# Layer 1's gathers spread between the products of gate and weight, its norm one expert earlier, and an empty buffer place of layer 0 counted elsewhere

## The edit

In layer 0 the empty place of the expert's gate (EX_GATE) in the first 16 steps is counted at the first matmul of `level6_y`, ahead of the turned queries, and no longer together with them. In layer 1 the rows are dealt out differently over the slots between the biases and the experts; the gathers issued after the eighth product reach as far as the next chunk's slots between the biases; and the norm of the next chunk moves from the seventh expert (`e == 6`) to the sixth (`e == 5`). The total number of rows and gathers stays 128.

```diff
             def filled(kh, c, f):
 
-                return 1 if has_unit(kh, c) else 1 + {QUERIES: 1, QUERIES_T: 1, VALUES0: 2}.get(f, 0)
+                return 1 if has_unit(kh, c) else 1 + {QUERIES: 1, VALUES0: 2}.get(f, 0)
...
                 for b in range(B):
                     m = pe.transpose(psF[f % 2][:, b * P:(b + 1) * P], src(b), ident[:, :])
-                m.then_inc(s["filled"], filled(kh, c, f))
+                m.then_inc(s["filled"], 1)
...
             def level6_y(kh, c):
                 H = P // 2
+                empty_gate = not has_unit(kh, c + 1)
                 wait(pe, "join_xs", kh, c, 2)
                 pe.nop(nofuse=True)
                 for n in range(2 * B):
                     v, b = n // B, n % B
                     m = pe.matmul(psI[c % 2][0:H, n * H:(n + 1) * H], Xs6[H:P, v, b, :], TT[c % 2][H:P, v, b, H:P], start=True, stop=True)
+                    if n == 0 and empty_gate:
+                        m.then_inc(s["filled"], 1)
                 m.then_inc(s["join_mm"], 1)
...
-BIAS_ROWS = 6
-SLOT_ROWS = ((0, 6, 6, 4, 6, 4, 0, 2), (0, 4, 6, 4, 6, 4, 0, 2), (0, 4, 6, 4, 6, 4, 0, 0), (0,) * E1)
+BIAS_ROWS = (2, 4, 4)
+SLOT_ROWS = ((4, 6, 4, 4, 4, 2, 2, 2), (4, 2, 4, 2, 4, 2, 2, 2), (4, 2, 4, 2, 4, 0, 0, 0), (0,) * E1)
 
 def rows_until(c, e):
 
-    return B * TOPK + sum(sum(SLOT_ROWS[i]) for i in range(c)) + sum(SLOT_ROWS[c][:e]) + BIAS_ROWS * min(c + 1, NC - 1)
+    return B * TOPK + sum(sum(SLOT_ROWS[i]) for i in range(c)) + sum(SLOT_ROWS[c][:e]) + sum(BIAS_ROWS) * min(c + 1, NC - 1)
...
                     weighted(c, e)
                     if e == 3:
                         out_bias(c)
-                    gathers(rows_until(c, e) + RING)
+                    gathers((rows_until(c, e) if e < E1 - 1 or c == NC - 1 else rows_until(c + 1, 0)) + RING)
...
                     if b < B - 1 and c + 1 < NC:
-                        rows(BIAS_ROWS // 3)
+                        rows(BIAS_ROWS[b])
...
                     hidden(c, e)
-                    if e == 6 and c + 1 < NC:
+                    if e == 5 and c + 1 < NC:
                         layernorm(c + 1)
```

## What the kernel has to compute

```python
x = hidden_states
xn = _layernorm(x)
x = x + _L0_attn_ref(xn, ...) + _L0_ffn_ref(xn, ...)     # y[flat_e, p] * topk_w, summed over the 8 choices of a token
xn = _layernorm(x)
x = x + _L1_attn_ref(xn, ...) + _L1_ffn_ref(xn, ...)

def _L1_ffn_ref(x, router_w, w1, w2, w3):
    topk_vals, topk_idx = lax.top_k(xf @ router_w.T, 2)
    topk_weights = softmax(topk_vals)
    gate = silu(einsum('nd,edf->enf', xf, w1))
    value = einsum('nd,edf->enf', xf, w2)
    expert_out = einsum('enf,efd->end', gate * value, w3)
    out = sum(expert_out[topk_idx, tok] * topk_weights[..., None], axis=1)
```

## Baseline

| | before |
|---|---|
| median of three runs | 3254.77 us (3247.52 to 3255.02) |
| the profiled execution | 3266.36 us, span 3264.5 us |
| TensorE busy | 2833.2 us (87%) |
| VectorE busy | 2387.8 us (73%) |
| ScalarE busy | 1764.7 us (54%) |
| GpSimd busy | 1282.7 us (39%) |

### Profiler output for the unedited kernel

One profiled execution on the slowest core, in us unless ns is written; L12 is line 12 of the kernel. 1 busy time (PEld: TensorE's weight loads), 2 busy tenths in 40 slices (PEclk: granted clock), 3 DMA queues, 4 the chain that ended last, 5 costly groups with the idle time before them and its releaser, 6 DMA issues. The chain is left out here.

```text
span 3264.5 us, 129187 instructions
## 1 busy us (share of the span) xinstructions
PE 2833.2 (87%) x52496; PEld 2330.3 (71%) x52496; DVE 2387.8 (73%) x5106; ACT 1764.7 (54%) x5625; POOL 1282.7 (39%) x1156
## 2 busy tenths in 40 slices
PE   2688888888899999999999999999999999657788
PEld 1477677777788878787878787878787878534445
DVE  7477676676777777777787778777777787266775
ACT  1355555555666666666666666666666666311111
POOL 4545455454433333333333433333333333145531
PEclk7799998998999999999999999999999999878888
DMA  4211101010111111111111111111111111432211
GB/s 161 76 43 52 39 20 39 24 38 16 40 32 39 32 39 32 39 32 46 37 42 29 42 29 42 29 42 29 42 29 42 29 42 34 135 134 78 84 58 39
DMA packets 94202, 155.58 MB, mean 48 GB/s; under 512 B 17238, under 2 KB 61829, under 8 KB 92403
## 3 DMA queue, kind: packets, MB, share of 16 engines
q1 hardware_dynamic: 69779, 112.45, 11.7%
q0 software_dynamic: 12288, 24.19, 2.4%
q10 hardware_dynamic: 11520, 10.49, 0.9%
HBM read 115.18 MB, written 41.29 MB: 48 GB/s over the span
## 5 line engine op out<-in xcount | busy, mean ns | idle before, releaser
L1275 DVE SCALAR_TENSOR_TENSOR p_y<-p_xr,p_cw,p_y 128x512 f32<-128x512 f32 x768 | 679.8, 893 | 58.9 <-ACT p_y L1024 40.2
L714 PE MATMUL p_psF<-xnS,p_w_hl 128*128 128x512 f32 x1536 | 450.8, 432 | 26.5 <-PEq L586 21.1
L1082 ACT ACTIVATE p_Xs<-p_psI 128x256 f32<-128x256 f32 (+1 forms) x386 | 160.4, 416 | 575.2 <-PE p_psI L762 448.1
L1501 POOL TENSOR_TENSOR p_E<-p_E,p_sj 128x512 f32<-128x512 f32 x128 | 131.8, 1050 | 797.6 <-DVE p_sj L1302 797.6
L714 PEld LDWEIGHTS p_psF<-xnS,p_w_hl 128*128 128x128 f32 x1536 | 290.9, 203 | 85.8 <-issue 21.5
L771 PE MATMUL p_psI<-p_Xs,p_DTc 32*32 32x32 f32 x16384 | 225.2, 197 | 100.3 <-issue 93.4
L1509 POOL TENSOR_TENSOR p_M<-p_ATc,p_masks 128x512 f32<-128x512 f32 x128 | 172.7, 1354 | 339.5 <-ACT p_ATc L1062 339.5
L1320 DVE TENSOR_TENSOR p_ATP<-p_psF,p_E 128x512 f32<-128x512 f32 x256 | 166.2, 687 | 187.8 <-PE p_psF L749 179.4
L771 PEld LDWEIGHTS p_psI<-p_Xs,p_DTc 32*32 32x32 f32 x16384 | 184.1, 108 | 158.4 <-issue 143.9
L762 PEld LDWEIGHTS p_psI<-p_Dc,p_M 32*32 32x32 f32 x16384 | 177.2, 106 | 140.5 <-issue 133.1
L762 PE MATMUL p_psI<-p_Dc,p_M 32*32 32x32 f32 x16384 | 211.1, 195 | 66.0 <-DVE p_DTc L1338 34.1
(11 more groups left out here) (328 smaller groups left out, 6590.7 us busy)
## 6 DMA issues: line engine op xcount, KB each, us to landing
p_ab<-decays SPq DMA_DIRECT2D x64, 512.0 KB
p_w_raw<-in_w_in SPq DMA_DIRECT2D x17, 768.0 KB
expert_out<-p_ye ACTq DMA_DIRECT2D x80, 128.0 KB
p_wgu<-in_w_gu SPq DMA_DIRECT2D x56, 176.0 KB
expert_in<-p_zero SPq DMA_DIRECT2D x16, 512.0 KB, 8.7
p_xe<-expert_in SPq DMA_DIRECT2D x56, 128.0 KB
p_wd<-in_w_down SPq DMA_DIRECT2D x56, 88.0 KB
p_wout<-in_w_out SPq DMA_DIRECT2D x16, 256.0 KB
```

The lines of the kernel that those rows point to most:

```text
L714: m = pe.matmul(b4(psF[f % 2][:, :]), w_hl[:, wp, kt, ty * P:(ty + 1) * P], xnS[:, xp, kt, :].rearrange("p (b t) -> p b t", b=B)[:, :, c * ...
L1082: act.activation(dst, src, ACT.Copy).then_inc(s["xs" if l < 5 else "join_xs"], 1)
L1275: m = dve.scalar_tensor_tensor(y[:, ty, :, :], xr[:, ty, :, tap:tap + P], cw[:, ty, tap:tap + 1], y[:, ty, :, :], ALU.mult, ALU.add)
```

## Measured

New time over old: 0.983, so faster.

The kernel became faster: 3200.00 us (median, 3192.06 to 3210.29) against 3256.06 us (3247.52 to 3266.65), a ratio of 0.983 with a 95% interval of 0.9809 to 0.985, so 56 us less.

What follows compares the result with a forecast made beforehand. Two stages were taken as bound by engines waiting for one another. Layer 1's 10 + 3 + 6 - 1 = 18 us and layer 0's 4 us led to 3233 us, between 3221 and 3247; chance of faster 0.86.

Steps and rivals of the forecast that it cites:

- the mechanism named first: Layer 1: a product waits in GpSimd's queue behind gathers, eight between chunk 1's first and second product, 9.9 us.
- the price of layer 0's buffer place: First 16 steps of layer 0: TensorE's 5.8 us wait for ScalarE's empty gate place should mostly go, 4 us.
- the norm's move: Layer 1, sixth expert: VectorE works during gathers that held it; about 5 us less in chunks 1 and 2, 3 counted each.
- the gathers' term: Layer 1: gathers issued at the end of the chunk before bring the second product 5 us sooner in each of two chunks.
- the smaller terms: Layer 1: chunk 2 gains some 3 us, without gathers between products and with fewer row sums; chunk 0 gains nothing.
- The way in which it could have ended slower: Chunk-end gathers outlast the weights' arrival, holding three chunks' first products some 4 us each; chunk 0 loses 5 us: 3267 us, chance 0.03.
- The other half: Layer 1, in the slower case: VectorE takes up what the bursts gave; no separate size given.

## Looking back

### Why the gain was more than twice the forecast

The forecast was 3233 us, 22 us less than before: 18 us from layer 1 and 4 us from layer 0. Measured were 56 us less. With layer 1's part of the change alone the kernel took 31.5 us less, with layer 0's part alone 19 us less, so both terms were too small. The direction was right, and so was the mechanism named first, the gathers that stand between two products. Three steps failed: the price of layer 0's buffer place that was counted late (4 us forecast, 19 measured); the norm's move (6 us forecast, 16.3 measured), in which TensorE's clock was put at nothing; and, less, the size of the gathers' term (10 us forecast, 16.3 measured).

A hidden value is VectorE's product for one expert, eight in each of the four chunks of layer 1. "Between the chunks" is the stretch from a chunk's eighth hidden value to the next chunk's first, "inside" the time from the first to the eighth.

1. **Missing: TensorE's clock between the chunks.** The forecast gave the norm's move 6 us, for VectorE's order alone. With the norm put back at the seventh expert and all else changed, chunks 0 to 2 took 255.8 us instead of 239.5: the move is worth 16.3 us there. 4.0 us of them lie inside the chunks. The other 12.3 us lie between the chunks, where VectorE's norm isn't, and 10.1 us of these are TensorE's busy time, though it runs no more matmuls there (97 a stretch, 105 to 108 with the norm at the sixth expert). There TensorE runs down product, logits and output projection one after the other, and with the norm at the seventh expert it had waited just ahead of them (5.6 and 5.9 us in chunks 0 and 1, twice 1.6 us in chunk 2). Its granted clock was 0.77 to 0.84 of 2.4 GHz over the stretch, and in chunk 1 the eight matmuls of the down product took 3.78 us at a granted 0.50, the lower of its two levels, 1.2 GHz. With the norm at the sixth expert they took 1.89 us, and the clock was 0.95 to 0.99 over the stretch. The idle time has not gone (5.6 us in chunk 1), but now stands ahead of the seventh down product, and the low clock is spent there. That the clock is the cause is shown: with the norm at the seventh expert and useless matmuls in TensorE's wait, the two stretches that had them took 32.8 and 32.2 us at a clock of 1.00, instead of 35.2 and 37.6 us, and the third, without them, 35.4 us at 0.77. The Trainium skill, "TensorE: Matmul & The Clock Gate", section "HAM oscillation — how this bites in real kernels", describes a related case: a loop whose matmuls wait for DMA in each turn, so that each turn starts at the lower clock. The traces agree that the matmuls behind a wait run at half speed (3.78 us behind it, 1.89 us without); that the wait is for VectorE and not for DMA is the difference.

2. **Too small: the empty gate place of layer 0.** This is the buffer place that stands empty in the first 16 steps and that ScalarE could hand back only after the block of turned queries. The forecast took 4 us, from the row of TensorE's matmuls for the projection of z, which showed 5.8 us of waiting for that place. With this part of the change alone the kernel took 3247.1 us against 3266.4, 19 us less (13 to 28). The step that failed is the reading of one row: TensorE's weight loads waited longer for the place than the matmuls did (9.0 us against 5.4 us over the same 15 step lengths; the page before had 9.6 us for them over the whole span), and ScalarE, once late with the gate place, was also late with the next one, the turned queries' (6.7 us more). Both waits, 15.7 us, are gone after the change, and the first 16 steps took 656.5 to 672.9 us in the four kernels with it, 681.8 to 689.8 us in the three without, at much the same granted clock (0.92 to 0.94). The first explanation after the result was that ScalarE's next work, the compact step, came earlier. It fell: with compact moved ahead of the gate place, and the place so handed back later (26.8 us of waiting), the first 16 steps took 697.8 us. The rest of the 19 us is not traced to a row.

3. **Right, too small: the bursts of gathers.** The forecast took 5 us in each of two chunks, as it allowed about 5 us from the first product to the second once no gathers stand between. With the early gathers alone the time from the first to the second hidden value fell from 11.2 to 1.9 us in both chunks, 9.3 us each, and the kernel took 3249.9 us against 3266.4, 16.6 us less. The kernel before had shown the 1.9 us in its chunk 3, which has no gathers. In the whole change, where row sums stand in that slot, the time fell to 3.5 us. The reason is as forecast: GpSimd issues these gathers while it waits for the weights.

4. **Right: the smaller terms.** Chunk 2, with no gathers between its products and fewer row sums, was to gain 3 us: from the second to the eighth hidden value it took 40.1 us before, 36.4 with the rows dealt anew and the norm at the seventh expert, 35.7 after. Chunk 0 was to gain nothing, though the sum takes 1 us off for it without a reason: inside it took 59.8 us before and 61.6 after, as ten gathers now follow its first product; the stretch behind fell from 35.0 to 32.4 us, as its clock rose from 0.78 to 0.95.

5. **The way in which it could have ended slower** was real but small. Gathers at the end of a chunk do outlast the arrival of the weights: at the start of chunk 2 they hold the first product for 3.0 us, not 4, and VectorE waits 3.4 us for it at the start of chunks 1 and 2 alike. Chunk 3 is spared, as all 128 gathers have been issued before it. It is the new dealing of the rows that does this: with the early gathers alone VectorE waited 1.2 us, as before. The other half, that later work takes up what the bursts gave, held for 2.3 us in chunk 1.

Step by step chunks 0 to 2 took 269.9 us before, 253.6 with the early gathers, 255.8 with the rows dealt anew as well, and 239.5 with the norm moved too. Inside, these are 169.1, 154.4, 150.1 and 146.1 us; between the chunks 100.7, 99.2, 105.7 and 93.4 us. So the new dealing of the rows gained 4 us inside and lost 6.5 between, where the first products came late, and gave nothing by itself. Of the 30 us that layer 1 gained in these traces 23 lie inside the chunks, most of them by the early gathers, and 7 between them: TensorE was busy for 9.9 us less there than before (93.0 to 83.2 us), and 2.5 us of that went to new waiting. With 19 us from layer 0 this makes some 50 of the 56 us; the rest is smaller than the intervals.

### What to carry to other kernels

When an engine is late with one handed-back buffer, add up all waits that hang on its lateness, and read them from TensorE's weight loads as well as from its matmuls. When work is moved that TensorE waits for, ask which instructions follow the wait, since in these traces they ran at the low clock: let the wait stand ahead of a short stretch, not of a long serial chain. Issue a queue's fetches where the engine waits anyway, and look at what stands behind the last of them.

### What the runs showed of the hardware that was not expected

TensorE's clock could stay at the low level through a long chain of work. In chunk 1 with the norm at the seventh expert the down product (3.78 us for 8 matmuls), the logits (3.42 us for 16) and most of the output projection (6.53 us for 16) ran slowly from 3077.2 us on, at a granted clock of 0.50 to 0.55, with waits of no more than 0.7 us between; the same took 1.89, 1.85 and 3.72 us where TensorE had been busy before. It isn't always one stretch: in chunks 0 and 2 of the same kernel the down product was slow (3.59 and 3.50 us), the logits ran at full speed (1.85 us at 1.00), and the output projection was slow again (6.69 and 6.65 us at 0.53 and 0.54), behind waits of 0.4 and 0.7 us. No run here shows what decides between the two.

Extra work that nothing reads made a kernel faster: chunks 0 and 1 took 95.4 + 78.6 us with it, 97.6 + 85.5 us without.
